# A new merge order for the instruction streams of ScalarE, VectorE and GpSimd in a two-layer perceiver kernel

**Profiler page.** How to read it: one execution, slowest core, us unless ns; L and a number is a source line. 1 busy time by engine, 2 the same in 40 slices (tenths; PEclk the granted TensorE clock), 3 DMA queues, 4 the chain that set the end, 5 groups by cost and what they waited for, 6 DMA issues and landing times.

```text
span 509.5 us, 9055 instructions
## 1 busy us (share of the span) xinstructions
PE 485.5 (95%) x3354; PEld 331.8 (65%) x3354; DVE 343.9 (68%) x846; ACT 271.6 (53%) x601; POOL 127.7 (25%) x107
## 2 busy tenths in 40 slices
PE   9999999999999998999999999999999998999992
PEld 7666565557665555456545588888888787874551
DVE  4664745897456957566376587877899788764335
ACT  3878761837842238880167257978976353312111
POOL 2872411110001001454046830322302021210003
PEclk9999999999999999999999999999999999989998
DMA  8994770000000100475658840313169004792001
GB/s 288 285 321 78 177 155 0 1 0 3 1 0 2 31 1 1 91 116 103 148 162 147 146 165 1 86 43 84 41 171 391 3 2 144 241 361 81 1 2 41
DMA packets 79003, 52.42 MB, mean 103 GB/s; under 512 B 52464, under 2 KB 74992, under 8 KB 78832
## 3 DMA queue, kind: packets, MB, share of 16 engines
q1 hardware_dynamic: 78528, 51.11, 37.4%
q10 hardware_dynamic: 432, 0.73, 0.5%
HBM read 38.73 MB, written 0.52 MB: 77 GB/s over the span
## 4 chain that ended last, share of the span: by engine, by line
PE 69%; DVE 13%; ACT 7%; DMA 4%; issue 3%; POOL 2%; SPq 0%; DVEq 0%; ACTq 0%; POOLq 0%
PE ps L663 10%; PE ps L829 8%; PE ps L811 8%; PE ps L697 6%; PE ps L699 3%; PE ps L1041 3%; PE ps L1070 3%; PE ps L796 3%; PE ps L680 3%; PE ps L783 2%; PE ps L731 2%; PE ps L488 2%; ACT arena L1207 2%; DMA ctx_tr<-in_ctx 2%; DMA pt<-arena 2%
## 5 line engine op out<-in xcount | busy, mean ns | idle before, releaser
L663 PE MATMUL ps<-ctx_tr,qtl 128*128 128x512 f16 x384 | 89.4, 379 | 0.5 <-ACT arena L1222 0.4
L1222 ACT ACTIVATE arena<-ps 128x512 f32<-128x512 f32 x64 | 37.8, 595 | 63.3 <-PE ps L663 62.1
L663 PEld LDWEIGHTS ps<-ctx_tr,qtl 128*128 128x128 f16 x384 | 36.7, 98 | 41.3 <-issue 2.2
L697 PE MATMUL ps<-ctx_nat,pt 128*128 128x512 f16 x152 | 52.0, 379 | 1.8 <-DVE pt L1752 1.1
L829 PE MATMUL ps<-arena,ctx_tr 128*128 128x256 f16 x384 | 47.9, 273 | 1.7 <-DVE ctx_tr L1925 1.6
L1438 POOL TENSOR_TENSOR rstd<-mv,small 128x2 f32<-128x2 f32 x13 | 9.3, 712 | 159.0 <-DVE mv L1583 155.7
L1476 POOL TENSOR_TENSOR arena<-arena 128x512 f16<-128x512 f32 x32 | 38.2, 1206 | 38.6 <-DVE arena L1761 38.6
L1207 ACT ACTIVATE arena<-arena,small 128x512 f32<-128x512 f32 x64 | 45.4, 713 | 3.8 <-DVE small L1747 3.7
L1738 DVE TENSOR_REDUCE mx<-arena 128x1 f32<-128x512 f32 x64 | 40.5, 676 | 3.3 <-ACT arena L1222 3.0
L829 PEld LDWEIGHTS ps<-arena,ctx_tr 128*128 128x128 f16 x384 | 36.5, 98 | 8.9 <-DVE ctx_tr L1925 2.7
L699 PE MATMUL ps<-ctx_nat,pt 128*128 128x256 f16 x152 | 41.4, 273 | 0.0
(11 more groups left out here) (351 smaller groups left out, 1019.3 us busy)
## 6 DMA issues: line engine op xcount, KB each, us to landing
ctx_nat<-in_w_e SPq DMA_DIRECT2D x8, 1024.0 KB, 11.3
ctx_tr<-in_w_e SPq DMA_DIRECT2D x6, 1024.0 KB, 12.0
work<-in_ctx SPq DMA_DIRECT2D x8, 512.0 KB, 6.5
ctx_tr<-in_ctx SPq DMA_DIRECT2D x8, 512.0 KB, 8.5
work<-in_w_vo SPq DMA_DIRECT2D x8, 512.0 KB, 3.9
ctx_nat<-in_w_l SPq DMA_DIRECT2D x4, 512.0 KB, 4.5
arena<-in_w_e SPq DMA_DIRECT2D x2, 1024.0 KB, 6.9
wts<-in_rows SPq DMA_DIRECT2D x1, 1024.0 KB, 6.8
```

What stands on the lines that cost most here:

```text
L663: mm = pe.matmul(ps[:, n % 2, :], qtl[:, qh, d, u * P:(u + 1) * P], CT[:, t0:t0 + KT, kh, d, :], start=(i == 0 and d == 0), stop=(i == 2 a ...
L697: pe.matmul(ps[:, acc, :], pt[:, 0, i * P:(i + 1) * P], CN[:, t].rearrange("p h d -> p (h d)"), start=(c == 0 and i == 0), stop=False, ski ...
L1222: act.activation(S[:, n % SRING, :], ps[:, n % 2, :], ACT.Copy).then_inc(s("score_copied"), 1)
```

**Timings so far.**

| | before |
|---|---|
| median of 3 runs | 511.3 us (509.88 to 512.09) |
| span of the profiled execution | 509.5 us, 9055 instructions |
| TensorE, matmul busy | 485.5 us (95%), 3354 matmuls |
| TensorE, weight load busy | 331.8 us (65%) |
| VectorE busy | 343.9 us (68%), 846 instructions |
| ScalarE busy | 271.6 us (53%), 601 instructions |
| GpSimd busy | 127.7 us (25%), 107 instructions |
| chain that ended last | PE 69%, DVE 13%, ACT 7%, DMA 4%, issue 3%, POOL 2% |

**Task.**

```python
def reference(x, ctx_1024, ...):                     # x (2,256,256), ctx (2,4096,256)
    x = x + _L0_xattn_ref(_layernorm(x), ctx_1024, ctx_1024, Wq, bq, Wk, bk, 32, 0)   # softmax(q k^T / 32) ctx
    x = x + _L0_attn_ref(_layernorm(x), ...)         # causal linear attention, 64 heads of width 4
    x = x + _L0_ffn_ref(_layernorm(x), ...)          # 3 cycles of a gated "coupling" net: 256-128-64-1, GELU
    x = x + _L1_xattn_ref(_layernorm(x), ctx_1024, ...)  # softmax(q k^T / 16) v
    x = x + _L1_attn_ref(_layernorm(x), Q, K, VO)    # 16 heads, rank 64: softmax(xq xk^T / 16) x VO
    x = x + _L1_ffn_ref(_layernorm(x), ...)          # attention with 4 heads, then top-1 of 8 experts
    return x
```

**Change tried.** The four strings of `MERGED` are new. On TensorE only the 21 steps of `f` go; the order of everything else is as before. On ScalarE, VectorE and GpSimd each stream has the same number of steps, in a new interleaving: on VectorE, for instance, all seven context preparations (`7P`) now come ahead of the first maximum (`M`), and of the `b` steps of the next query's projection, one comes three `a` steps later and one thirteen `a` steps earlier; on GpSimd one low half (`L`) comes ahead of a layer norm (`s`).

```diff
@@ -113,24 +113,23 @@
 MERGED = (
     "P 3S P 3S P 3S P 4S P S P 4S P 12S 5x 2T 5S 3V 2T S 3V 5S 5V 2T 3V 5S T V 2S 3V T 7V T 2V T 7V 2T 6V T 7V 2T 5V "
     "T 12V 10S b 3S 4b 20S 2T 3S b 3V S b 2T 2S 4b 4V S T 5S b 2V S b 2V T 2S 4V T 5V T b 3V 3b 3V T b T b V b 2V b V "
-    "b 2V T b 5V 2T 6V 2b 2V b T b 4V b 2T 2V b 13V 4b 3f b a 2f b 2a b 2a 6f b 6f 4b f b 3f 6a 12S a 2S a 8S a 2S 5a "
-    "S 4a 8S 4a S a 3S V a V 4S 3V S 4a 2V a V 6S a 18V a 10V O 10V a O 5a 18V 3S O 6S O 22S e 12S 5V 5S 33V O 3V O "
-    "23V r O r O 4r q 2r 2p 2A 3p 2B 2A 2p 2M B 2M 2A p B 2N 3M B 2A 2N B 2M 2N B M 2N 2A M B M 2N 3M 2A N 2B N 3M N "
-    "B 2A N 2M B 3N 2M 3N 2M 2B 2A N 2M 3N B M 2A N M B 2M 2A 2N 2B N 2M N 2M 2A N M 2B M 2N 2A N B 2M N M B N M 2N "
-    "2A 2M B 2M y N B 3N 2M 2A y 2N y M B M y 2N 2B 2M N y 2N 2M 2A 2N y B 2N 2M y B 2A 2M y B 2M B 4N 2M B 4N M y M "
-    "y 2M 4N",
-    "P C 4P 2C 2P C 2P 2C P 3C P E C 3E x 2H C 2E C H P 2E H P C P 2H 3C P 2H 2E H E H 2E P 2H 3E 4H 5C b 4C b 2E C E "
-    "2H C 4E H 4C b 2H E C 2H 5E H 4b 2H 3b H b E H 2E 2b 2H 2b 2H 7b a 2b a b 3C a 5C 8a C 2E 2a C a C a E C a 3E 2a "
-    "C a C a E 2C E a 8E a 9C E C 2E C E 2C 2E C 2E C e C e 4E e E 4e E e 2E v 2e 5r 2q 3r 2p 2A 3p v 2B v 2A 2p N v "
-    "B N 3v B v 2A N 2v B A 2v N A B 2v B N A N B A N 3v B 2A N v B N B p v B v N 2A 3v 2N B v B 2v 2A v N B 3v 2A N "
-    "B 2v N B 2A B N y N 2A 2B 2N A B A N 2B A N B y N A N A 2B 2N A N B y B 2A N B 2A N 2B N y N B y 2N",
-    "2P M 2P 2M 3P 5M 2x M L x M 3L 3M L M L 2M L F 5L 2F x 4L F 2b 2M b M 4b M 4b 4M 5b 2L 2M 4b M 7b L 6b 2M L M L "
-    "3b 2M L b L 2b L F L F 2L 3b 5L 3b 2F 3a 5b 2a b 17a b 13a b 5a 8M 3a 3L 3a 3L 6M L 2M 3L 3a 2L 2F 2a L F 2a 2L "
-    "2a L a F a 4F 6M e 2M e 4L 5M 3L M L 2M 3L e F 2L F L F 2L 4F r e F q r q 3r 2q 3r p 2A 2D 4p 2A 2B 2D 2p B 2N "
-    "2A B 2D N 2A B D N B D B N 2A N B 2D A N B A 2D N B 2A N 2B N p 2D 2N B 2A D B D N B 2A 2D N B 2A N B 2D N B 2A "
-    "y D N B y B N D 2A N D B y N B y D 2A N 2B N y 2D 2y 2A N B D y N B N 3y D N B 2A y B D N y D A B A D y D N 2B y "
-    "2N y B N y N y",
-    "3s 12L s 4L s 16L 9s 16v 4w",
+    "b 2V T b 5V 2T 6V 2b 2V b T b 4V b 2T 2V b 13V 5b a b 2a b 2a 6b 6a 12S a 2S a 8S a 2S 5a S 4a 8S 4a S a 3S V a "
+    "V 4S 3V S 4a 2V a V 6S a 18V a 10V O 10V a O 5a 18V 3S O 6S O 22S e 12S 5V 5S 33V O 3V O 23V r O r O 4r q 2r 2p "
+    "2A 3p 2B 2A 2p 2M B 2M 2A p B 2N 3M B 2A 2N B 2M 2N B M 2N 2A M B M 2N 3M 2A N 2B N 3M N B 2A N 2M B 3N 2M 3N 2M "
+    "2B 2A N 2M 3N B M 2A N M B 2M 2A 2N 2B N 2M N 2M 2A N M 2B M 2N 2A N B 2M N M B N M 2N 2A 2M B 2M y N B 3N 2M 2A "
+    "y 2N y M B M y 2N 2B 2M N y 2N 2M 2A 2N y B 2N 2M y B 2A 2M y B 2M B 4N 2M B 4N M y M y 2M 4N",
+    "2P C 3P 2C P C 2P C P C P 4C 3E P 2E H 2E H C 2P x C 3H C H C E 2C H P E H E H E H 2E 2H 3E 2H 2P 2H 6C b 2C b C "
+    "2E C 2H 2E 2C 2E 2H C E C b H 2C E H 4E 2H E 2b H 5b 2H b 2E H E b H 2b H b 2H 7b a b a 2b 3C a 3C 2a C 5a C a C "
+    "2E 2a C a C a E C a 2E C E 2a C 2a E C E C a 8E a 9C E C 2E C E 2C E C 3E 2C 3e 8E 6e r e 3r q 2r q 2r 2p 2A 2p "
+    "2v p 2B p 2A p v N v B 2v N B v 2A 2v N B v A v A N B 3v N 2v 2B N 2A N 2v p v B A N A B 2v B v N 2v A B A N 4v "
+    "N 3v 2B v N 2A N B 2A N B N A 2B A N y N 2A 2B N A B N A N 2B A N y A N B N B A N B A B 2N A y B A N B A B N A B "
+    "y 2N B y 2N",
+    "7P 8M x M x 5L 4M L 3M L 2x 9L 4F 2b M b 3M 5b M 3b 4M 3b M 2L 13b L 5b 2M b 3M L 2b L b M L 2b L b 4L b F 2b 5L "
+    "3b 3F 3a 5b 2a b 20a 2b 13a M 2a 7M 3a 3L M 3a L 4M 2L M L M L M 2a 2L a L a L 2F L 2a 2L F 3a L F 2a 4F e 7M e "
+    "M 4L 5M 2L M L 2M 5L F L F L F 2L 2F 2e 2F r F r q r q 2r 2q 3r p 2A 2D 4p 2A 2B 2D 2p N 2A 2B N 2D N A B A 2D N "
+    "B A N A 2B N 2D N A B A D B N D A B A N B p N 2D N B 2A N B D N D B 2A 2D N B 2A N D 2B D N 2A y D N B 2A B N 2D "
+    "B N 2y N B y D 2A B 2N 2y B D y 2A D N D B N B 2y N y D A y N A B y 2D B y A N B D y A B N D y B 2N y B N y N y",
+    "3s 13L s 3L s 16L 9s 16v 4w",
 )
```

**Predicted.** The prediction took TensorE to set the time: 511.3 us, less 0.5 us for the unread matmuls and 1.0 us net for the new orders, gives 509.8 us, range 506.5 to 513.0 us.

**Outcome.** The kernel now needs 0.57% less time.

The changed kernel takes 507.07 us (median of 4 runs, 506.65 to 507.24) against 510.75 us (509.88 to 512.09) before. The ratio of the two is 0.9943 with a 95% interval of 0.9925 to 0.9961: 0.57% or 2.9 us faster, and the interval reaches from 2.0 to 3.8 us. The profiled execution has a span of 505.2 us, against 509.5 us.

What follows compares the result with a forecast made beforehand.

Steps and rivals of the forecast that it cites:

- TensorE sets the time, its idle time is the room: Whole kernel: TensorE bounds the time; at the fill-in matmuls only 1.31 and 1.12 of 15 us are idle.
- The unread matmuls give 0.5 us of their 2.3 us: TensorE's side stream: 21 removed fill-in matmuls take 2.3 us; about 0.5 us is gained, the rest becomes waits for VectorE.
- The new orders give 1.0 us net: ScalarE, VectorE and GpSimd: new orders can only shorten TensorE's waits, the three largest 4.2 us together; 1.0 us net gain.
- the start of the sum: Time of the kernel before, 511.3 us, from which the forecast subtracts its gains.
- the waits (1.6, 1.5 and 1.1 us the largest): TensorE's three largest waits in the old profile, 4.2 us together; pieces of them may go.
- The one piece that the prediction named: Second batch's linear attention: projection steps three later on VectorE bring the chain forward by 0.7 us; TensorE waits for it once.
- New waits of the same size may appear: TensorE: pieces of the listed waits may go and new ones of the same size appear, leaving 1.0 us net gain.
- the small sum allowed for: The 1.0 us of net gain counted for the new orders, with new waits already allowed for.
- A moved step stalls TensorE directly, 515 us: Score copy, exponential or half done later on ScalarE or VectorE: three or four stalls of 1.1 us, nothing gained, give 515 us.

**Why the prediction was right in its range and low in its gain.**

The main cause of the measured outcome, 2.9 us less (ratio 0.9943, interval 0.9925 to 0.9961), is the new order on ScalarE, VectorE and GpSimd: with it alone and the unread matmuls kept, the ratio was 0.9938. What it does is to shift VectorE's instructions against GpSimd's. At two places of the old order VectorE stood still because GpSimd was at work, and TensorE waited behind VectorE, 1.09 us at 61 us and 1.39 us at 425 us; the new order has neither wait. That these stalls are GpSimd's doing was shown by leaving the old order alone and letting GpSimd start only behind VectorE: 0.9957 of the time, 2.2 us faster. In the changed kernel the gain of the first place doesn't last: at 214 us it is 0.89 us behind the kernel before, and what it ends with comes from the waits that are gone at 227, 235, 246 to 283 and 425 us and, in this pair of executions, from 1.5 us of the granted clock.

**TensorE sets the time, its idle time is the room.** Right. Its order is the same, every engine does the same work, and the gain can be read off its waits.

**The unread matmuls give 0.5 us of their 2.3 us.** In the old order taking them out alone gave 1.3 us (0.4 to 2.1), in the new order nothing (0.9938 with them, 0.9943 without). The reason given, that they stood in front of waits for VectorE, held: where they stood, the following matmuls started within 0.22 us of their old time, since they wait for VectorE's chain, busy for 14.31 of 15 us before and 14.35 after. The 1.3 us came from 246 to 283 us, where waits of 0.24, 0.53 and 0.67 us for turned tiles vanished; the new orders take the same waits away with the unread matmuls kept, which fits that no gain is seen on top of them. In the old order four of VectorE's rounding copies (from f32 to the f16 half) there took 0.3 to 0.8 us longer than usual (2.5 us together), with the unread matmuls out three (1.3 us together); that this is the cause is argued, not shown.

**The new orders give 1.0 us net.** This is the step that was mis-sized: they gave 3.2 us (2.1 to 4.2). It makes up most of the 2.7 us between the forecast 509.8 us and the measured 507.07 us; another 0.55 us is the start of the sum, 511.3 us from three runs, where four give 510.75 us. The prediction took the waits (1.6, 1.5 and 1.1 us the largest) as one number each and asked only how far a step was moved. It didn't look at why VectorE was late. A sum of 128x1 that takes 1.96 us stands in the old trace, between others of 0.16 and 0.21 us, and that is not a matter of queueing: one step's place decides about all of it. With the unread matmuls out and the new order only up to 95 us the kernel was 1.6 us faster than with the old order throughout, with it only from 315 us on 1.7 us, and with both of these parts and the old order between them it took 505.84 us, 0.9916 of before. GpSimd's own order was the old one in all three, so its one swapped step isn't needed for this. Two more waits of the old order, 1.05 us at 227 us and 0.65 us at 235 us, go in the new one and have the same cause: VectorE's 1.37, 1.38 and 1.55 us in front of them fell to 0.47, 0.47 and 0.74 us when GpSimd was made to wait. Of the three largest waits the one for ScalarE didn't shrink, it grew from 1.5 to 2.0 us. The one piece that the prediction named, a projection step that comes three steps later on VectorE and brings the chain of the linear attention forward by 0.7 us, gave nothing: TensorE's wait there, at 173 us, was 0.72 us before and 0.80 us after. (Of the two projection steps that moved, the other comes ten steps earlier, not thirteen.)

**New waits of the same size may appear.** Right, and they cost more than the small sum allowed for. From 61 to 214 us the new order gives back nearly 3 us of its lead. The changed kernel with the old order put back between 95 and 200 us is 0.9910 of before, 1.7 us better than the changed one. In that stretch the new order puts two closing instructions of 0.48 us ahead of the statistics of a norm, which start 1.3 us later.

**A moved step stalls TensorE directly, 515 us.** That steps moved on ScalarE or VectorE would stall TensorE, whose order is fixed, and cost some 4 us, didn't come for the whole change, but it is what each engine's order does alone: VectorE's new order with ScalarE's old one takes 515.22 us, and ScalarE's with VectorE's old one 524.52 us. One of the latter's stalls is 3.6 us. The two orders work only as a pair.

**The granted clock was not in the prediction.** In the profile of the changed kernel it was at half (the 1.2 GHz level) from 155.6 to 159.0 us, and eight matmuls took 3.64 us, not 1.99 us. TensorE had been busy for 0.86 us of the 2 us from 152 to 154 us, and for 1.44 us of the 1.6 us behind them. With the new orders and the unread matmuls kept, the clock stayed at 1.00 there, but so it did in the nine other profiles without the unread matmuls; taking them out is not enough for it. It cost little, for with the unread matmuls kept TensorE waited there for VectorE for 0.90 us, and in the changed kernel it didn't: the transposes ahead of this stretch start at 154.23 us with them and at 153.98 us without, those behind it at 158.57 and 158.85 us, so some 0.5 us were lost, and by 170 us the changed kernel was 0.12 us ahead again. The Trainium skill describes such a gate, which lowers TensorE's clock after idleness ("TensorE: Matmul & The Clock Gate", Part 1); the trace agrees in direction at 156 us. It doesn't near 450 us: there the clock fell in the kernel before, with TensorE busy for 5.79 of the 6 us from 444 to 450 us.

**What to carry to other kernels.**

Where TensorE waits for VectorE, look at the length of each VectorE instruction and not only at its place: one that is far above others of its form, runs beside a GpSimd instruction and ends with it or just behind it is likely held up. For the small sum here a wait on GpSimd, or the form with one tensor and a scalar pointer, took the whole delay away (1.96 us to 0.16 or 0.21 us). Hold GpSimd back only where its result isn't needed soon: at 58 and 421 us it gave 2.2 us, at 223 and 233 us it only moved the wait to a DMA. Interleaved orders of engines that wait on each other are to be changed together and tested part by part; here the new order up to 95 us and that from 315 us on each brought the kernel, the unread matmuls out, to the time of the whole change, and the part between them gave nothing.

**What the runs showed of the hardware.**

- **VectorE stands still while GpSimd works, by form.** While GpSimd ran instructions that read SBUF, held up were a sum of two SBUF tensors (128x1, 1.96 us, not 0.16), a scaling in SBUF of 128x256 f32 (two took 2.44 us, not 0.62) and a rounding copy in SBUF. Not held up were the same sum with a scalar pointer (0.21 us) and an operation of which one of two tensors is in PSUM (the error half of the probabilities, 128x512, 0.69 us while GpSimd ran, as without it). The Trainium skill says in "SBUF — State Buffer" (section "SBUF: two separate sides") that VectorE and GpSimd share a pair of ports as "an **exclusive lock**, not a bandwidth split", which a VectorE instruction asks for in a 2-port mode or with two inputs in SBUF, the latter only against a GpSimd instruction that reads SBUF, and whoever starts first keeps it for the whole instruction. The traces agree: GpSimd had started 0.17 us ahead of the sum that took 1.96 us, and the two ended within 0.01 us. That the modes of the scaling and of the copy are such 2-port modes no run here shows.
- **The total of it did not fall.** Summed over VectorE's instructions that took over 0.25 us more than the median of their form, the excess is 13.8 us in the kernel before (17 instructions) and 13.6 us in the changed one (21). Every one of them ran beside a GpSimd instruction and ended 0.02 to 0.55 us behind its end. The new order has no fewer meetings than the old one; most are moved to rounding copies behind which TensorE doesn't wait at once.
- **The clock near 450 us differs from execution to execution.** With the unread matmuls out of the old order it was at half from 447.0 to 457.3 us, in the kernel with the new orders up to 95 us and from 315 us on not at all, though TensorE's instructions there are the same. Length; PE, PEld, DVE, ACT, POOL busy us (instructions); clock, DMA, GB/s:

```profile
448.00:452.00 4.00, 3.95 (x12) 2.92 (x11) 0.61 (x2) 0.77 (x2) 0.00 (x0) 0.50 1.10 348
452.00:456.00 4.00, 4.00 (x22) 3.29 (x21) 2.52 (x12) 0.00 (x0) 0.70 (x1) 0.50 1.09 376
```

```profile
448.00:452.00 4.00, 3.09 (x33) 2.58 (x33) 3.46 (x16) 0.00 (x0) 0.70 (x1) 1.00 1.11 356
```

  In the profile before it was at half from 450.5 to 453.9 us, in the one of the changed kernel not. 1.5 us of the 4.3 us between the two spans are this. Of the 14 kernels' profiles ten have such a stretch at this place of the program, and the runs without a profile show the same in their mean clock: of the 69 runs made of the kernel before beside the experiments, the 12 with 0.994 or more took 509.3 us on average, the 41 with 0.991 or 0.992 took 510.6 us. The two runs of the changed kernel with 0.995 or more took 506.9 us, so 2.5 us of its gain are there at the same clock. What sets the fall off there is open.
- **A score copy behind a load.** In the old order ScalarE takes the cut of the next context group, which waits for its DMA, ahead of a score copy. TensorE waited at 31 us for that copy for 0.31, 0.44, 0.67, 0.98 and 1.31 us in five traces of that order, and not at all in two more of it. With the copy first, as in the new order, seven traces have no wait for it, and none of over 0.22 us for ScalarE at this place. So part of what a single pair of traces shows at 31 us is chance.
